# Other rows' layer norm and key/value products placed beside the main matmul stream, with DMA transposes

### Which function is being tuned?

```python
xn = layernorm(x)
qkv = xn @ Wqkv                       # 32 query heads, 1 key head, 1 value head
scores = q @ k.T * d**-0.5 + slope[h] * (pos_k - pos_q)     # causal
s = softmax(scores) @ v @ Wo
h = silu((xn @ Wg.T) * ag) * ((xn @ Wu.T) * au)
g = silu((h @ Wd.T) * ad)
out = x + s * g
```

### Which lines change?

The schedule starts with the eight own tiles, with the first two weight blocks (`mh`) placed between their transposes as the halves of `xn` become complete. Then, for each of the 24 other tiles, 22 pairs of main matmuls (`LNM`) follow its normalisation in the schedule, and after every second tile come the key/value products of 256 rows. The other tiles are transposed by a DMA issued from ACT's queue, from the one `xntok` to the one `xcv`, and so are the values at the end. The own tiles load into three x buffers; the third lies where `xcv` does, so other tiles use two. Weight loads wait only for the ring and, first, for tile 1. The first 18 weight blocks are gate and up, then comes query head 0; the rest is spread over the attention.

```diff
@@ -28,6 +28,8 @@
 LAG = 4
 RING = 4
 TAIL = 5
+FIRST = 18
+LNM = 22
 
 
 def _alibi_slopes(n=NH):
@@ -109,10 +111,10 @@
 
 M["xtile"] = 101760
 M["xntok"] = 134528
-M["vT"] = 150912
-M["wkv"] = 159104
-M["xcv"] = 175488
-assert M["xcv"] + 49152 <= 229344
+M["vT"] = 142720
+M["wkv"] = 150912
+M["xcv"] = 167296
+assert M["xcv"] + 16384 <= M["at"]
 
 M["atT"] = 101760
 M["wo"] = 167296
@@ -140,11 +142,13 @@
 def main_items():
 
     ffn = [(kind, ic) for ic in range(IC) for kind in ("g", "u")]
-    items, done = [("q", 0)], 0
-    total = len(ffn) + NH - 1 - TAIL
+    items, done = ffn[:FIRST] + [("q", 0)], FIRST
+    start = 32 * (FIRST + 1)
+    total = 32 * (len(ffn) + NH - TAIL) - start
     for h in range(1, NH):
 
-        upto = int(total * (2 * h - 1) / (NU + 1) - h) // 2 * 2
+        at = start + total * (2 * h - 1) // (NU + 1)
+        upto = (at // 32 - 1 - h) // 2 * 2
         items += ffn[done:upto] + [("q", h)]
         done = upto
     return items + ffn[done:]
@@ -154,22 +158,41 @@
 NPAIR = 32 * len(ITEMS)
 
 
+def other_runs(x):
+
+    runs, o = [], 256 * x
+    while o < 256 * (x + 1):
+        blk, r = o // OTH, o % OTH
+        n = min(OTH - r, 256 * (x + 1) - o)
+        whole = (256 * (x + 1) - o) // OTH
+        if r == 0 and whole > 1:
+            runs.append((o - 256 * x, whole * OTH, blk, 0, whole))
+            o += whole * OTH
+        else:
+            runs.append((o - 256 * x, n, blk, r, 1))
+            o += n
+    return runs
+
+
+def x_buf(i):
+
+    return i % 3 if i < 8 else i % 2
+
+
+def x_turn(i):
+
+    return sum(x_buf(j) == x_buf(i) for j in range(i + 1))
+
+
+def x_after(i):
+
+    return next((j for j in range(i + 1, 32) if x_buf(j) == x_buf(i)), None)
+
+
 def schedule():
 
-    ev = [("ln", 0)]
-    for i in range(32):
-        if i + 1 < 32:
-            ev.append(("ln", i + 1))
-        ev.append(("nm", i))
-        for g in range(8):
-            ev.append(("tr", i, g))
-        if i in (3, 7):
-            ev.append(("kv", i // 4))
-        if i >= 8 and (i - 8) % 3 == 2:
-            ev.append(("kv", 2 + (i - 8) // 3))
-    for q in range(8):
-        ev.append(("vt", q))
-    pos, released = 0, 0
+    ev = []
+    pos, released = 64, 0
 
     def main(upto):
         nonlocal pos
@@ -183,13 +206,36 @@
             ev.append(("rel", released))
             released += 1
 
-    main(32)
+
+    for i in range(8):
+        ev.append(("ln", i))
+        ev.append(("nm", i))
+        if i >= 4:
+            ev.append(("mh", (i - 4) // 2, 0, 16 * (i % 2), 16 * (i % 2) + 16))
+        for g in range(8):
+            ev.append(("tr", i, g))
+        if i in (3, 7):
+            ev.append(("kv", i // 4))
+    ev.append(("mh", 0, 1, 0, 32))
+    ev.append(("mh", 1, 1, 0, 32))
+
+    for i in range(8, 32):
+        ev.append(("ln", i))
+        ev.append(("nm", i))
+        ev.append(("tt", i))
+        release()
+        main(pos + LNM)
+        if i % 2 == 1:
+            ev.append(("kv", 2 + (i - 8) // 2))
+    ev.append(("vt",))
+    main(32 * (FIRST + 1))
     release()
     bound = 12
-    total = NPAIR - 32 - 32 * TAIL
+    start = pos
+    total = NPAIR - start - 32 * TAIL
     for n in range(NU + 1):
-        base = 32 + total * n // (NU + 1)
-        share = 32 + total * (n + 1) // (NU + 1) - base - bound
+        base = start + total * n // (NU + 1)
+        share = start + total * (n + 1) // (NU + 1) - base - bound
         load = []
         for t in range(SLOTS):
             w = 300
@@ -274,11 +320,12 @@
     wring = sb("wring", [128, RING, HC, 128], BF16)
     sgs = sb("sgs", [128, 2, 512], F32)
     hst = sb("hst", [128, 2, TQ], BF16)
-    xtile = sb("xtile", [128, 2, HID], F32)
-    xntok = sb("xntok", [128, 2, HID], BF16)
+    xtile = [sb(f"xtile{i}", [128, HID], F32, at="xtile", off=i * 16384) for i in (0, 1)]
+    xtile.append(sb("xtile2", [128, HID], F32, at="xcv"))
+    xntok = sb("xntok", [128, HID], BF16)
     vT = sb("vT", [128, S], BF16)
     wkv = sb("wkv", [128, 2, HC, 128], BF16)
-    xcv = [sb(f"xcv{i}", [128, HC, 384], BF16, at="xcv", off=i * 24576) for i in (0, 1)]
+    xcv = sb("xcv", [128, HC, 256], BF16)
     atT = sb("atT", [128, NH, TQ], BF16)
     wo = sb("wo", [128, 2, HC, 128], BF16)
     sst = sb("sst", [128, 2, TQ], F32)
...
@@ -324,12 +371,11 @@
                       (mask, maskd))
             for j, (dst, src) in enumerate(consts):
                 q.dma_start(dst[:], src[:, :]).then_inc(SM[f"c{j}"], 16)
-            for i in range(32):
-                if i >= 2:
-                    q.wait_ge(SM["xn"], i - 1)
+            def x_load(i):
                 src = (x_own[i * 128:(i + 1) * 128, :] if i < 8
                        else x_oth[(i - 8) * 128:(i - 7) * 128, :])
-                q.dma_start(xtile[:, i % 2, :], src).then_inc(SM[f"x{i % 2}"], 16)
+                q.dma_start(xtile[x_buf(i)][:], src).then_inc(SM[f"x{x_buf(i)}"], 16)
+
             def at_store(m):
                 q.wait_ge(SM["at"], m + 1)
                 q.dma_start(at_d[m // 2, :, 512 * (m % 2):512 * (m % 2) + 512], at[:, m % 2, :]
@@ -349,8 +395,14 @@
                 q.wait_ge(SM["h"], ic + 1)
                 q.dma_start(h_d[ic, :, :], hst[:, ic % 2, :]).then_inc(SM[f"hd{ic % 2}"], 16)
 
+            x_load(0)
+            x_load(1)
+            x_load(2)
             for ev in sched:
-                if ev[0] == "spread" and ev[1] >= 1:
+                if ev[0] == "nm" and x_after(ev[1]) is not None:
+                    q.wait_ge(SM["xn"], ev[1] + 1)
+                    x_load(x_after(ev[1]))
+                elif ev[0] == "spread" and ev[1] >= 1:
                     at_store(ev[1] - 1)
                 elif ev[0] == "rel" and ITEMS[ev[1]][0] == "u":
                     h_store(ITEMS[ev[1]][1])
@@ -394,10 +446,9 @@
         @block.gpsimd
         def _(g):
             g.dma_start(I_bf[:], ident[:, :]).then_inc(SM["c6"], 16)
+            g.wait_ge(SM["x1"], 16)
             for f in range(2):
                 g.dma_start(wkv[:, f, :, :], wkv4[f, :, :, :]).then_inc(SM["wkv"], 16)
-            g.wait_ge(SM["vte"], 8)
-            g.wait_ge(SM["kv"], 20)
             for k, (kind, idx) in enumerate(ITEMS):
                 if k >= RING:
                     g.wait_ge(SM["fm"], k - RING + 1)
@@ -431,13 +482,16 @@
                 for c in range(4):
                     cc = 4 * g + c
                     ins = t.matmul(P[:, S_BK[k % 2], c * 128:(c + 1) * 128],
-                                   xntok[:, i % 2, cc * 128:(cc + 1) * 128], I_bf[:],
+                                   xntok[:, cc * 128:(cc + 1) * 128], I_bf[:],
                                    start=True, stop=True)
                 ins.then_inc(SM["trp"], 1)
 
             def kv(x):
                 t.wait_ge(SM["wkv"], 32)
-                t.wait_ge(SM["trev"], 32 * (x + 1) if x < 2 else 64 + 24 * (x - 1))
+                if x < 2:
+                    t.wait_ge(SM["trev"], 32 * (x + 1))
+                else:
+                    t.wait_ge(SM["tt"], 16 * 2 * (x - 1))
                 if x >= 1:
                     t.wait_ge(SM["kve"], 2 * x)
                 for f in range(2):
@@ -446,23 +500,22 @@
                             out = P[:, (PV_BK, RS_BK)[f], :]
                             rhs = xn[:, cc, 512 * x:512 * x + 512]
                         else:
-                            out = P[:, (PV_BK, RS_BK)[f], 0:384]
-                            rhs = xcv[x % 2][:, cc, :]
+                            out = P[:, (PV_BK, RS_BK)[f], 0:256]
+                            rhs = xcv[:, cc, :]
                         ins = t.matmul(out, wkv[:, f, cc, :], rhs,
                                        start=(cc == 0), stop=(cc == HC - 1))
                     ins.then_inc(SM["kv"], 1)
 
-            def vt(q):
-                t.wait_ge(SM["kve"], 20)
-                if q >= 2:
-                    t.wait_ge(SM["vte"], q - 1)
-                else:
-                    t.wait_ge(SM["trev"], 256)
-                for c in range(4):
-                    j = 4 * q + c
-                    ins = t.matmul(P[:, S_BK[q % 2], c * 128:(c + 1) * 128],
-                                   vT[:, j * 128:(j + 1) * 128], I_bf[:], start=True, stop=True)
-                ins.then_inc(SM["vtp"], 1)
+            def main_half(k, half, lo, hi):
+                if lo == 0:
+                    t.wait_ge(SM[f"w{k % RING}"], 16)
+                    t.wait_ge(SM["trev"], 32 * (half + 1))
+                for cc in range(lo, hi):
+                    ins = t.matmul(P[:, 2 * k + half, :], wring[:, k, cc, :],
+                                   xn[:, cc, 512 * half:512 * half + 512],
+                                   start=(cc == 0), stop=(cc == HC - 1))
+                if half == 1 and hi == HC:
+                    ins.then_inc(SM["fm"], 1)
 
             def main(lo, hi):
                 for p in range(lo, hi):
...
@@ -614,10 +667,10 @@
             nac = [0]
 
             def ln(i):
```

(63 more changed lines are left out.)

### What did one profiled run look like?

One profiled execution on the slowest core, in us unless ns is written; L12 is line 12 of the kernel. 1 busy time (PEld: TensorE's weight loads), 2 busy tenths in 40 slices (PEclk: granted clock), 3 DMA queues, 4 the chain that ended last, 5 costly groups with the idle time before them and its releaser, 6 DMA issues.

```text
span 5883.3 us, 81814 instructions; the slowest of 8 cores (5868.8 to 5883.3 us)
## 1 busy us (share of the span) xinstructions
PE 5484.6 (93%) x27680; PEld 2617.3 (44%) x27680; DVE 2409.9 (41%) x5047; ACT 2056.2 (35%) x3866; POOL 194.2 (3%) x371
## 2 busy tenths in 40 slices
PE   2545999999999999999999999999999999999999
PEld 1233444444444444444444444444444444444444
DVE  4443456555555556555555566555000000000000
ACT  2332455555555555454455555454000000000000
POOL 0000000000000000000000000000000000000000
PEclk9666999999999999999999999999999999999999
DMA  4333433333333333333333333333765665555554
GB/s 131 130 134 102 78 66 68 72 67 67 65 68 66 72 68 68 66 65 68 65 69 73 66 67 70 62 70 68 181 165 111 135 145 119 117 117 119 120 118 103
DMA packets 127956, 541.34 MB, mean 92 GB/s; under 512 B 13504, under 2 KB 21824, under 8 KB 92992
## 3 DMA queue, kind: packets, MB, share of 16 engines
q0 software_dynamic: 52848, 339.79, 33.3%
q1 hardware_dynamic: 74704, 196.31, 9.6%
HBM read 811.34 MB, written 64.49 MB: 149 GB/s over the span
## 4 chain that ended last, share of the span: by engine, by line
PE 82%; DMA 6%; DVE 5%; ACT 3%; issue 2%; SPq 1%; DVEq 0%; ACTq 0%; POOLq 0%
PE P L477 44%; PE P L602 20%; PE P L586 6%; PE P L520 4%; PE P L497 4%; PE P L510 4%; DMA xtile<-x_oth 3%; DVE bst L619 3%; DMA xtile<-x_own 1%; DVE xntok L632 1%; ACT u L816 1%; SPq L362 1%; DMA hC<-h_d 1%; DMA s_d<-sst 1%; PE P L528 0%
## 5 line engine op out<-in xcount | busy, mean ns | idle before, releaser
L477 PE MATMUL P<-xn,wring 128*128 128x512 bf16 x13056 | 3139.6, 380 | 12.0 <-DMA wring<-wq 11.9
L477 PEld LDWEIGHTS P<-xn,wring 128*128 128x128 bf16 x13056 | 1262.3, 98 | 1375.8 <-issue 23.1
L824 ACT ACTIVATE p<-u 128x512 bf16<-128x512 f32 (+15 forms) x1536 | 752.8, 493 | 857.9 <-DVE u L647 856.6
L666 DVE TENSOR_TENSOR acc<-acc,u 128x512 f32<-128x512 f32 (+15 forms) x1472 | 762.3, 518 | 527.1 <-ACT u L816 349.1
L816 ACT ACTIVATE u<-P,skp 128x512 f32<-128x512 f32 (+15 forms) x1536 | 818.2, 545 | 262.5 <-PE P L497 184.0
L647 DVE TENSOR_TENSOR u<-u,mb 128x512 f32<-128x512 f32 (+15 forms) x1536 | 757.0, 518 | 8.7 <-DVE acc L666 6.5
L602 PE MATMUL P<-hA,wd 128*128 128x512 bf16 x2560 | 559.2, 380 | 8.9 <-DMA wd<-wd 8.9
L497 PE MATMUL P<-qt,ktsb 128*128 128x512 bf16 (+15 forms) x1536 | 479.6, 312 | 44.6 <-ACT u L816 41.7
L744 DVE TENSOR_TENSOR sE<-gE,sE 128x512 f32<-128x512 f32 x64 | 44.3, 692 | 1113.4 <-ACT gE L882 1110.2
L510 PE MATMUL P<-p,vk 128*128 128x512 bf16 (+15 forms) x1536 | 458.8, 312 | 6.1 <-ACT p L824 5.9
L882 ACT ACTIVATE gE<-P,ad_t 128x512 f32<-128x512 f32 x64 | 44.1, 689 | 1167.8 <-PE P L602 1137.1
(11 more groups left out here) (55 smaller groups left out, 2291.5 us busy)
## 6 DMA issues: line engine op xcount, KB each, us to landing
wring<-wg POOLq DMA_DIRECT2D x86, 1024.0 KB, 8.6
wring<-wu POOLq DMA_DIRECT2D x86, 1024.0 KB, 8.4
xtile<-x_oth SPq DMA_DIRECT2D x24, 2048.0 KB, 8.0
wd<-wd POOLq DMA_DIRECT2D x64, 704.0 KB, 7.8
wd<-wd POOLq DMA_DIRECT2D x64, 672.0 KB, 7.7
wring<-wq POOLq DMA_DIRECT2D x32, 1024.0 KB, 8.2
wo<-wo POOLq DMA_DIRECT2D x32, 1024.0 KB, 10.7
h_d<-hst SPq DMA_DIRECT2D x86, 256.0 KB, 6.1
```

Of the source, the lines that this page charges most:

```text
L477: ins = t.matmul(P[:, st + half, :], wring[:, k % RING, cc, :], xn[:, cc, 512 * half:512 * half + 512], start=(cc == 0), stop=(cc == HC - 1))
L666: ins = v.tensor_tensor(acc[:, n % 2, 512 - N:512], acc[:, n % 2, 512 - N:512], ub[half][:, o:o + N], ALU.max)
L824: s.activation(pb[half][:, 2 * o:2 * o + N], ub[half][:, o:o + N], AF.Exp).then_inc(SM["p"], 1)
```

### How fast was the old version?

| quantity | before |
|---|---|
| time, median of 3 | 5890.01 us (5886.92 to 6361.46) |
| profiled execution: its time, its span | 5884.82 us, 5883.3 us |
| PE busy | 5484.6 us, 93% |
| DVE busy | 2409.9 us, 41% |
| ACT busy | 2056.2 us, 35% |
| main stream (line 477), PE busy | 3139.6 us in 13056 matmuls |
| granted TensorE clock over the span, each core | 0.969 to 0.971 |

### What happened to the run time?

Run time went up by 2.1%.

The change makes the kernel slower: the ratio to before is 1.0211, 95% interval 1.0182 to 1.0241, or 6011.4 and 6012.0 us against 5885.3 to 5890.0 us. (The chip sometimes holds the cores of one die at a lower clock; such executions raise the medians, 6471.8 after and 5888.5 before, and are left out of the ratio and of every comparison here, so the profile after is read on core 4, whose die was not held.) Its span is 5986.4 us at a granted clock of 0.964.

The account below looks back on a forecast made before the run. A serial chain of load, statistics and normalisation bounds the kernel until 577 us. Moved main work gains 577 + 256 - 500 = 333 us (5,557 us); DMA transposes lose 115 (5,670 us). Predicted 5,660 us, range 5,550 to 5,880.

Parts of the forecast that it names:

- 25.9 us of TensorE work: Other tiles, per pair: 44 main matmuls a tile (9.5 us each tile) and 64 half-width products (6.9 us); 311 us for twelve.
- What bounds the kernel before: First stage, until 577 us: serial load, statistics, normalisation, about 16 us a tile; main matmuls moved there come off the end.
- The own tiles: Start of the kernel: with three loads under way and one normalised buffer, ends at 180 us, containing two weight blocks (28 us).
- The transpose: Other tiles: two DMA transposes in series with a normalisation and products make 35 us a pair, 115 us lost in all.
- T: Time of one DMA transpose of another tile, which no row times; taken as 12 us.
- The later stage: Attention and remaining main stream: no loss counted; every main matmul moved into the first stage comes off the end, 0.216 us each.
- 500 + 115: End of the other tiles' stage: near 500 us at TensorE's pace, plus 115 us lost to the DMA transposes.
- The strongest way to slower: Other tiles: transposes of 30 us make a pair 71 us, costing 545 us, ending at 6,100 us; slower overall had 0.18.

### Why was the prediction wrong?

**Main cause.** The change moves the normalisation and key/value products of the 24 other tiles beside the main matmul stream and lets the DMA engines transpose them. Those transposes run while x loads and weight loads use the same engines. A 1 MB transpose that lands in 6.7 to 9.7 us when both loads are almost left out landed in 17.5 us (median), at worst 43.8 us, with both loads in full. With one normalised and one transposed buffer, two normalisations, two transposes and the products follow each other in every pair of tiles, and a pair took 60.6 us where the forecast counted 25.9 us of TensorE work; 41.6 of the 60.6 us are the two transposes. With TensorE transposes put back and all else kept, the kernel took 5711 us instead of 6012, and 5886 before: the transposes alone turn a gain of 2.9% into a loss of 2.1%.

**What bounds the kernel before: right.** The prediction said that a serial chain of load, statistics and normalisation holds the first 577 us, and that main matmuls moved there come off the end. The kernel with TensorE transposes shows it: over its other tiles TensorE is busy for 386 of 438 us, and it is 175 us faster than the kernel before.

**The own tiles: better than forecast.** Estimated to end at 180 us, with two weight blocks of the main stream among them, they ended at 131 us, with the last 50 or so matmuls of the two blocks still to run until 142. With three loads under way the first normalisations start 9 us apart (22.5, 31.7, 41.0, 50.3 us), where they stood 18 us apart before.

**The transpose: the step that failed.** The prediction wrote a pair of tiles as two transposes T, a normalisation (2.4 us), the products (6.9) and about 2 us between them, and took T as 12 us, against 8 us for a load of the f32 tile, which makes 35.3 us a pair. A pair took 60.6 us, 25.3 more. The chain over the other tiles shows where they are. The two transposes took 41.6 us a pair, 20.8 each for the 12 assumed, which is 17.6 of the 25.3 us. What stands around them took 19.0 us and not 11.3: the second tile's normalisation is in the chain too (4.8 us for 2.4), the products took 8.6 us, and 5.5 us lie between, mostly ACT's small instructions and issue. That part is no effect of the loads: with both loads almost left out, a pair took 32.7 us with transposes of 7.5 us, which leaves 17.7 us. So even at T = 12 us a pair would have taken 42 to 43 us, by an estimate from these numbers.

T itself was too small because the loads do not simply add. Weight loads alone made a pair 38.4 us, x loads alone 43.9, both 60.6, against 32.7 with neither. The packets of one transpose show the same step: 5.4 to 5.9 us of the 16 engines' time with at most one load beside it and 10.1 us with both. That the engines must carry both loads and the transposes was in the prediction; what it costs when all three meet was not.

The Trainium skill, Advanced Engine Details and Errata, section X-Bar Transpose (TRN2), says that transpose DMAs are as fast as regular ones and gives 350 to 400 GB/s. For a lone transpose the trace stays below that (1 MB in 6.7 us from issue to landing, about 157 GB/s with the start included), and beside a weight load it contradicts it: there both together moved 48 GB/s over 20 us.

**The later stage: a term put at nothing.** The prediction let the attention run at its old pace, without a reason. Taking 18 weight blocks out of it leaves fewer main matmuls to cover ACT: in the kernel before with nothing changed but those blocks run ahead of the attention, the span grew by 79 us, and TensorE waited 74.7 and 25.5 us for ACT where it had waited 39.8 and 5.9. The change shows the same waits, 74.6 and 25.4 us. The waits are 54 of the 79 us; the other 25 are not traced.

**The sum, corrected.** The forecast's terms give 5,670 us (before rounding to 5,660) with the stage of the other tiles ending at 500 + 115 = 615 us. It ended at 858 us, 243 later: 304 from twelve pairs at 60.6 instead of 35.3 us, 49 to the good from the own tiles, the rest rounding. 5,670 + 243 + 79 (attention) = 5,992 us; measured 5,986 us on the core from which the 858 us are read, 6,011 to 6,012 on the slowest. The strongest way to slower that the prediction named, transposes of 30 us, 71 us a pair and 6,100 us, is the one that happened, with transposes of 21 us and more around them. Its chance was low because the only number at hand for T was the time of a load that had the engines 0.36 busy.

**What stays open.** Why a transpose and a weight load slow each other so far in some stretches and not in others. The conversion in the weight load, with the bytes it reads, is about half of it: in the first nine pairs, where loads of the same blocks without it read half the bytes, a pair took 54.9 us instead of 63.1, and 45.2 without weight loads; which of the two it is, conversion or bytes, is not separated. Whether transposes from another queue or ordered behind the loads would keep their 7 us, or a second buffer at either step would take them off the chain, was not tried.

### What carries over to other kernels?

A DMA that runs in 7 us alone is no price for the same DMA in a serial chain beside two other streams: take the price with those streams running, or leave it to an engine whose time is known (the TensorE transposes cost 3.8 us more a pair than nearly undisturbed DMA transposes, 36.5 against 32.7, and 24.1 us less than the disturbed ones). Work that fills a gap in one stage is taken out of another; look at what it covered there before counting the gap as gain. With one buffer at each of two steps, as here, the times of the steps stand in one chain: count each of them, the second normalisation too.

### What did the runs show of the hardware that was not expected?

- The DMA engines can be 0.74 busy and move less than at 0.36: 128 GB/s over the other tiles of the change, 131 GB/s over those of the kernel before (bytes as the profile counts them).
- A DMA transpose here is cut into 4128 packets of about 254 bytes (26.22 MB in 103200 packets, 25 transposes), an x load into 144 of about 14.6 KB (2.10 MB in 144), and the issuing ACT queue is held for most of its duration (41.6 of 43.8 us in the longest). What stands behind it in that queue waits: TensorE's main matmuls waited 176 us in seven waits over the other tiles for an ACT instruction (L903) issued behind a transpose.

```profile
PE P L530 <- ACT sgs L903: 176.0, 7, 41.1
```

- TensorE's granted clock was 0.74 over the other tiles of the change, where it was busy for 49% of the time, and 0.93 where it was busy for 88% of the time (TensorE transposes); 64 half-width products took 8.5 to 9.6 us in ten of the twelve former pairs, which start after TensorE had waited for a transpose (granted clock 0.81 at 474 us), and 7.0 us in the other two, which follow main matmuls at once (1.00 at 530 us), as in the latter kernel.
